# Eight-core four-layer kernel: value copies split around the feed-forward affine step on ScalarE, and q and k rotated by VectorE before ScalarE squares them

## The chip, the cores and the metric

The kernel runs on the 8 cores of one Trainium2 chip. Every core runs the same program; cores 0 to 3 share one die, cores 4 to 7 the other. The metric is the device time in microseconds (us) of the slowest core, from the first to the last instruction of the launch. Lower is better.

Each core has TensorE (PE, matrix products), VectorE (DVE), ScalarE (ACT), GpSimd (POOL) and SyncE (SP, which issues the DMAs here). Each takes its own instructions strictly in order and waits on semaphores for the others.

## What is computed

The reference chains four residual layers on an input of 2 batches x 2048 tokens x 128 features. The second of them, a six-deep windowed-attention transformer, is where nearly all of the time goes and where the change lies:

```python
def attn_layer(x, Wqkv, qs, ksc, Wo):
    qkv = x @ Wqkv
    q, k, v = jnp.split(qkv, 3, -1)            # 16 heads of 64
    q = l2norm(q) * qs
    k = l2norm(k) * ksc
    q = q * cos * scale + rotate_half(q) * sin * scale
    k = k * cos * inv + rotate_half(k) * sin * inv
    out = local_attention(q, k, v)             # windows of 32, each looks at itself and the one before
    return out.reshape(b, n, INNER) @ Wo

def ffn_layer(x, g, bln, W1, b1, W2, b2):
    xn = (x - mu) / jnp.sqrt(var + 1e-05) * g + bln
    a, gate = jnp.split(xn @ W1 + b1, 2, -1)
    return a * jax.nn.gelu(gate, approximate=False) @ W2 + b2

for i in range(6):
    x = attn_layer(shift_tokens(x), ...) + x
    x = ffn_layer(shift_tokens(x), ...) + x
```

`shift_tokens` moves the upper half of the features by one token. The two layers before and after (a retention layer, a full causal attention and a mixture of experts) are untouched by the change.

## The kernel before, in words

Every core carries a whole sequence of 2048 tokens through the first two layers, as 16 blocks of 128 tokens. The transformer is one software pipeline over 96 block-layers (`G = 6 * 16`); step `st` of the loop `for st in range(-3, G + 7)` does the attention of block-layer `st`, and beside it pieces of older and younger ones. Each engine has its own copy of that loop, with its own hand-written order inside a step: `att_scalar(st)` for ScalarE, `att_vector(st)` for VectorE, `att_pool(st)` for GpSimd, and for TensorE a list of calls at the end of the loop. Nothing reorders them; all waits are semaphore counts.

PSUM has eight banks of 512 columns, here as four pairs. `D01` takes the q projection, `D23` the k projection, `D45` turned q and then the scores, `D67` turned k, then the values, then the turned probabilities.

In a step `st`, in the order of TensorE:

- `turn_q(st)` (L1344) and `turn_k(st)` (L1355) transpose the rotated q and k of this block; ScalarE copies them out (L815, L827, L831).
- Feed-forward pieces of older blocks (L1387, L1391), then the mask, then `project_qk(st)` (L1452 for q into `D01`, L1463 for k into `D23`) for the block-layer three ahead.
- `scores(st, 0)` (L1480), `project_v(st, 0)` (L1496): values of the first 64 tokens into both banks of `D67`; `scores(st, 1)`; `project_v(st, 1)`: values of the other 64 tokens into the same two banks. Each of its two banks may only be written when ScalarE has copied the first values out of it (`v_copied`).
- `turn_p(st - 1, 0)` (L1508) transposes half of the last block's probabilities into the first bank of `D67`, which waits until the third of the four value copies of this step has read that bank; `ffn_late`; `turn_p(st - 1, 1)`, which waits for the fourth; in 8 steps of a layer a small fusing product of weights; `values(st - 1, 0)` (L1522), `ffn_up` (L1429), `values(st - 1, 1)`.

On ScalarE a step ends the copies of q and k, takes the exponential of the scores of block `st - 1` (L840), squares the fresh q and k (L846, L848; the squares are summed for the norm), applies the feed-forward affine step (L857), makes two shifted inputs (L788 and L789, twice: one for the feed-forward, one for the next layer's attention, and the second of them only while there is a next layer, up to step 85), and then copies the values (four times L878: both banks after `project_v(st, 0)`, both after `project_v(st, 1)`). The copies of the turned probabilities (L885) and the gelus (L794) follow.

On VectorE a step sums the exponentials (L1068, L1073), rotates q (L1124, L1128, both reading `D01`), rotates k (the same two lines, reading `D23`), takes the maximum of the scores and subtracts it (L1089, L1093), and sums the squares of the step before (L1021). Only one of ScalarE and VectorE reads a q or k pair of banks at a time: here ScalarE squares first, and VectorE rotates when `sqq` or `sqk` says so. GpSimd adds the two halves of each rotation (L694, L696), divides the exponentials (L690) and takes the inverse root (L686). SyncE moves pieces of the value windows between partitions (L590 to L593), eight DMAs in most steps, once the values of the block before have been used (`pvdone`); the value copies of the next step wait for their landing (`vwin`).

## Time and profile before

| | |
|---|---|
| device time, median of 3 runs | 2229.39 us |
| the 3 runs | 2211.57, 2229.39, 2421.03 us |
| span of the profiled execution, slowest core (7) | 2271.0 us |
| span of core 0 in the same execution | 2227.6 us |
| PE busy, share of the span | 2106.3 us, 93% |
| PEld (weight loads, beside PE) | 1292.9 us, 57% |
| ACT busy | 1649.7 us, 73% |
| DVE busy | 1600.3 us, 70% |
| POOL busy | 1289.8 us, 57% |

The profile is of one execution, and its page shows the slowest core. Busy time is the sum over an engine's instructions; for PE the ends are modelled, so that 93% busy does not mean 93% of its peak. In the profiled execution the cores of the first die took 2219.3 to 2227.6 us and those of the second 2253.6 to 2271.0 us, at a lower granted TensorE clock. The steps are read from core 0, whose span is within 2 us of the median of the runs.

### The profile page before, as it was taken

The numbers are of one execution on the slowest core, as the hardware profiler recorded it, in microseconds if no ns is written. First come the engines' busy times: TensorE is split into PE (matmuls) and PEld (weight loads), VectorE is DVE, ScalarE is ACT, GpSimd is POOL, SyncE is SP. The second block draws the span as 40 slices with busy tenths as digits, with TensorE's granted clock in tenths as the row PEclk, the third lists the DMA queues.
The fourth block names the chain that finished last, engine by engine and source line by source line (L and its number), as shares of the span: only waits on it lengthen the run. The fifth ranks groups of instructions, "written<-read, shape, count | busy, mean of one in ns | idle before, by whom it ended". The sixth has DMA issues, their size and how long they took to land.

```text
span 2271.0 us, 53494 instructions; the slowest of 8 cores (2219.3 to 2271.0 us)
## 1 busy us (share of the span) xinstructions
PE 2106.3 (93%) x21328; PEld 1292.9 (57%) x21328; DVE 1600.3 (70%) x2078; ACT 1649.7 (73%) x2855; POOL 1289.8 (57%) x570
## 2 busy tenths in 40 slices
PE   7889999999999999999999999999999998748989
PEld 4456666665666666666666666666656665513444
DVE  4787676677677777777777777777777883456613
ACT  2356777777788888888888888888888887212553
POOL 2686665565576776667777766677677771110000
PEclk7778888888899999999999999999999998667999
DMA  3022232222332232422324223242222222051200
GB/s 90 9 69 64 70 76 64 59 60 57 81 86 64 59 73 64 104 64 60 79 66 109 66 66 74 64 94 74 64 60 64 64 66 54 18 111 32 75 28 25
DMA packets 67246, 149.25 MB, mean 66 GB/s; under 512 B 16925, under 2 KB 33830, under 8 KB 66606
## 3 DMA queue, kind: packets, MB, share of 16 engines
q1 hardware_dynamic: 66042, 142.68, 26.2%
q10 hardware_dynamic: 960, 3.15, 0.8%
q8 instruction: 174, 2.85, 0.5%
q14 instruction: 70, 0.57, 0.1%
HBM read 44.38 MB, written 2.24 MB: 21 GB/s over the span
## 4 chain that ended last, share of the span: by engine, by line
PE 58%; ACT 23%; issue 12%; DVE 3%; POOL 2%; DMA 1%; SPq 0%; ACTq 0%; POOLq 0%; DVEq 0%
PE D L1496 10%; PE D L1522 9%; PE D L1429 7%; ACT kTb L827 6%; PE D L1344 4%; PE D L1508 4%; ACT L817 4%; PE D L1452 3%; PE D L1480 3%; PE D L1463 2%; ACT kTb L831 2%; ACT TOK L848 2%; ACT VBUF L878 2%; DVE mxw L1183 2%; ACT hh L840 2%
## 5 line engine op out<-in xcount | busy, mean ns | idle before, releaser
L686 POOL TENSOR_TENSOR rn<-ss,mhalf 128x33 f32<-128x33 f32 (+2 forms) x102 | 551.2, 5404 | 168.7 <-DVE ss L1023 155.3
L1496 PE MATMUL D<-WB,XN 128*64 128x512 f32 x1536 | 395.7, 637 | 53.9 <-ACT VBUF L878 53.9
L690 POOL TENSOR_TENSOR hh<-hh,rr 128x1024 f32<-128x1024 f32 x96 | 182.7, 1903 | 417.8 <-DVE rr L1073 417.8
L1068 DVE TENSOR_REDUCE rs<-hh 128x16 f32<-128x1024 f32 x96 | 117.1, 1220 | 350.4 <-ACT hh L840 350.4
L878 ACT ACTIVATE VBUF<-D 128x512 f32<-128x512 f32 x384 | 222.1, 597 | 150.7 <-PE D L1496 147.3
L1480 PEld LDWEIGHTS D<-kTb,qTb 128*32 128x32 f32 x6144 | 164.7, 113 | 169.6 <-issue 158.8
L1128 DVE TENSOR_TENSOR TOK<-D,wA 128x1024 f32<-128x1024 f32 x192 | 232.9, 1213 | 0.0
L1480 PE MATMUL D<-kTb,qTb 128*32 128x128 f32 x6144 | 218.5, 286 | 9.9 <-ACT kTb L831 9.9
L1496 PEld LDWEIGHTS D<-WB,XN 128*64 128x64 f32 x1536 | 103.0, 141 | 212.1 <-issue 194.7
L1021 DVE TENSOR_REDUCE ss<-TOK 128x32 f32<-128x2048 f32 x96 | 218.5, 2276 | 0.0
L1522 PE MATMUL D<-VBUF,PTb 128*32 128x128 f32 x6144 | 216.1, 284 | 0.0
L1452 PE MATMUL D<-WB,XN 128*128 128x512 f32 x384 | 204.6, 658 | 6.2 <-DVE TOK L1128 5.3
L827 ACT ACTIVATE kTb<-D 64x1024 f32<-64x1024 f32 x192 | 194.0, 1010 | 1.7 <-PE D L1355 0.6
L1463 PE MATMUL D<-WB,XN 128*128 128x512 f32 x384 | 193.2, 628 | 0.0
L1429 PE MATMUL D<-RK,w 128*128 128x128 f32 (+1 forms) x1152 | 178.5, 294 | 2.3 <-DVE ss L1051 1.4
L1522 PEld LDWEIGHTS D<-VBUF,PTb 128*32 128x32 f32 x6144 | 163.7, 113 | 26.9 <-issue 10.1
L694 POOL TENSOR_TENSOR XC<-XC,TOK 128x1024 f32<-128x1024 f32 x64 | 151.5, 2367 | 27.7 <-DVE TOK L1128 27.7
L1429 PEld LDWEIGHTS D<-RK,w 128*128 128x128 f32 (+1 forms) x1152 | 147.5, 188 | 23.4 <-issue 20.4
L1124 DVE TENSOR_TENSOR XC<-D,wA 128x1024 f32<-128x1024 f32 x128 | 152.3, 1190 | 6.9 <-ACT TOK L846 6.0
L696 POOL TENSOR_TENSOR XC<-XC,TOK 128x1024 f32<-128x1024 f32 x64 | 151.0, 2359 | 0.1
L815 ACT ACTIVATE qTb<-D 128x1024 f32<-128x1024 f32 x96 | 98.5, 1026 | 69.8 <-PE D L1344 69.8
L1508 PEld LDWEIGHTS D<-con,hh 128*128 128x128 f32 x768 | 89.1, 145 | 86.6 <-issue 81.8
(242 smaller groups left out, 4124.4 us busy)
## 6 DMA issues: line engine op xcount, KB each, us to landing
VBUF<-VBUF SPq DMA_DIRECT2D x756, 128.0 KB, 2.3
TAB<-tabs_dram SPq DMA_DIRECT2D x96, 128.0 KB, 2.4
FUSE<-watt_dram SPq DMA_DIRECT2D x24, 256.0 KB, 3.6
WB<-watt_dram SPq DMA_DIRECT2D x12, 512.0 KB, 6.3
WB<-ew_dram SPq DMA_DIRECT2D x1, 2048.0 KB
VBUF<-ew_dram SPq DMA_DIRECT2D x1, 2048.0 KB
w<-W_dram SPq DMA_DIRECT2D x6, 341.0 KB, 6.6
kparts_dram<-hh SPq DMA_DIRECT2D x12, 128.0 KB, 2.6
```

Of the source, the lines that this page charges most:

```text
L686: pool.tensor_tensor(rn[:, st % 2, lo:hi], ss[:, st % 2, lo:hi], mhalf[:, lo:hi], ALU.pow).then_inc(s["powed"], 1)
L690: pool.tensor_tensor(sh, sh, rr[:, :].unsqueeze(2).to_broadcast([P, HEADS, 64]), ALU.mult).then_inc(s["pnorm"], 1)
L827: m = act.activation(KT[st % 2][rows, :, h, WIN:WIN + P], D67[rows, :].rearrange("p (a n) -> p a n", a=PAIRS), ACT.Copy)
L878: act.activation(VW[st % 2][:, x, b * CH:(b + 1) * CH], PB[6 + b], ACT.Copy).then_inc(s["v_copied"], 1)
L1021: dve.tensor_reduce(sums, SQH.rearrange("p (a d) -> p a d", d=DH), AX.X, ALU.add).then_inc(s["reduced"], 1)
L1128: return dve.tensor_tensor(swapped.rearrange("p (a q d) -> p a q d", q=2, d=32), src[:, :].rearrange("p (a q d) -> p a q d", q=2, d=32)[:, ...
L1429: m = pe.matmul(D23[0:fn, UP_AT[a][f]:UP_AT[a][f] + P], W1S[(b // NB) % 2][:, a * FF + f0:a * FF + f0 + fn], XAB, start=True, stop=True)
L1452: m = pe.matmul(PB[x], xb, WQ[l % 2][:, x * CH:(x + 1) * CH], start=True, stop=True)
L1463: m = pe.matmul(PB[2 + x], xb, WK[l % 2][:, x * CH:(x + 1) * CH], start=True, stop=True)
L1480: m = pe.matmul(D45[32 * r:32 * r + 32, p * P:(p + 1) * P], qTb[:, p * P + 32 * r:p * P + 32 * r + 32], KT[g % 2][:, p, :, 32 * r:32 * r + ...
L1496: m = pe.matmul(PB[6 + b][64 * h:64 * h + 64, :], blk_cols(XN, n, 0, 64 * x, 64), WVO[l % 2][:, h, 4 * b:4 * b + 4, :], start=True, stop=True)
L1522: m = pe.matmul(D01[32 * r:32 * r + 32, 0:D], PTb[:, p * P + 32 * r:p * P + 32 * r + 32], VW[g % 2][:, WINDOW_OF[r], p * D:(p + 1) * D], s ...
```

## The change

Four things move, and no instruction that computes is added or taken away.

- On ScalarE the four value copies are split by a new helper `copy_v(g, x)`: the first two (x = 0) now stand right behind the square of q and ahead of the feed-forward affine step; the last two (x = 1) stay where all four stood. The waits on `pvdone` and `vwin` stand ahead of the first two.
- On ScalarE the square of k moves behind the affine step, and both squares now wait for VectorE's rotation (`rotq`, `rotk`) instead of the projection.
- On VectorE the rotation of q moves ahead of the sum of the exponentials and waits for the projection (`att_projq`) instead of for the square; the rotation of k stays behind the sum, and waits for `att_projk`.
- On TensorE every wait that says "this pair of banks has been read" now names the squares (`sqq`, `sqk`) instead of the rotations, since the squares are now last.

```diff
@@ -794,6 +794,12 @@
                 return act.activation(GLB[0:fn, f, :], D23[0:fn, UP_AT[1][f]:UP_AT[1][f] + P], ACT.Gelu,
                                       bias=FVS[(b // NB) % 2][0:fn, 5 + f:6 + f])
 
+            def copy_v(g, x):
+
+                for b in range(2):
+                    act.wait_ge(s["v_ready"], 4 * g + 2 * x + b + 1)
+                    act.activation(VW[g % 2][:, x, b * CH:(b + 1) * CH], PB[6 + b], ACT.Copy).then_inc(s["v_copied"], 1)
+
             def att_scalar(st):
 
                 ffn = ffn_of(st)
@@ -840,12 +846,16 @@
                     act.activation(sh, sh, ACT.Exp, scale=float(DH) ** 0.5).then_inc(s["exped"], 1)
                 if st + 3 < G:
                     g = st + 3
-                    act.wait_ge(s["att_projq"], g + 1)
+                    act.wait_ge(s["rotq"], g + 1)
                     if g >= 1:
                         act.wait_ge(s["reduced"], g)
                     act.activation(SQH[:, 0:1024], D01[:, :], ACT.Square).then_inc(s["sqq"], 1)
-                    act.wait_ge(s["att_projk"], g + 1)
-                    act.activation(SQH[:, 1024:2048], D23[:, :], ACT.Square).then_inc(s["sqk"], 1)
+                if 0 <= st < G:
+                    if st >= 2:
+                        act.wait_ge(s["pvdone"], st - 1)
+                    if st >= 1:
+                        act.wait_ge(s[f"vwin{(st - 1) % 2}"], windows_in(st - 1))
+                    copy_v(st, 0)
                 if "up" in ffn:
                     b = ffn["up"]
                     fv = FVS[(b // NB) % 2]
@@ -855,6 +865,9 @@
                     if b % NB == 0:
                         act.wait_ge(s[f"ffw_in{(b // NB) % 2}"], 48 * (b // NB // 2 + 1))
                     act.activation(XAB, XHB, ACT.Identity, scale=fv[:, 0:1], bias=fv[:, 1:2]).then_inc(s["affine"], 1)
+                if st + 3 < G:
+                    act.wait_ge(s["rotk"], st + 4)
+                    act.activation(SQH[:, 1024:2048], D23[:, :], ACT.Square).then_inc(s["sqk"], 1)
                 if "shift" in ffn:
                     b = ffn["shift"]
                     act.wait_ge(s["y_added"], b + 1)
@@ -867,15 +880,7 @@
                     act.wait_ge(s["v_ready"], 4 * b + 4)
                     shifted(blk_cols(XN, b % NB), b).then_inc(s["xs_ready"], 1)
                 if 0 <= st < G:
-                    g = st
-                    if g >= 2:
-                        act.wait_ge(s["pvdone"], g - 1)
-                    if g >= 1:
-                        act.wait_ge(s[f"vwin{(g - 1) % 2}"], windows_in(g - 1))
-                    for x in range(2):
-                        for b in range(2):
-                            act.wait_ge(s["v_ready"], 4 * g + 2 * x + b + 1)
-                            act.activation(VW[st % 2][:, x, b * CH:(b + 1) * CH], PB[6 + b], ACT.Copy).then_inc(s["v_copied"], 1)
+                    copy_v(st, 1)
                 if 0 <= st - 1 < G:
                     g = st - 1
                     if g >= 1:
@@ -1062,6 +1067,13 @@
                         c = b % NB - (NB - NC)
                         dve.wait_ge(s["layer_out"], b + 1)
                         dve.tensor_tensor(chunk(XR, c), chunk(XR, c), inner(XL, c), ALU.add).then_inc(s["x2_ready"], 1)
+                if st + 3 < G:
+                    g = st + 3
+                    dve.wait_ge(s["tabs_ready"], g + 1)
+                    dve.wait_ge(s["att_projq"], g + 1)
+                    if g >= 3:
+                        dve.wait_ge(s["turnq"], g - 2)
+                    rotate(M1Q[st % 3], M2[:, 0:1024], D01, 0, g, s["addq"]).then_inc(s["rotq"], 1)
                 if 0 <= st - 1 < G:
                     g = st - 1
                     dve.wait_ge(s["exped"], g + 1)
@@ -1073,12 +1085,7 @@
                     dve.reciprocal(rr[:, :], rs[:, :]).then_inc(s["recip"], 1)
                 if st + 3 < G:
                     g = st + 3
-                    dve.wait_ge(s["tabs_ready"], g + 1)
-                    dve.wait_ge(s["sqq"], g + 1)
-                    if g >= 3:
-                        dve.wait_ge(s["turnq"], g - 2)
-                    rotate(M1Q[st % 3], M2[:, 0:1024], D01, 0, g, s["addq"]).then_inc(s["rotq"], 1)
-                    dve.wait_ge(s["sqk"], g + 1)
+                    dve.wait_ge(s["att_projk"], g + 1)
                     if g >= 3:
                         dve.wait_ge(s["turnk"], g - 2)
                     rotate(M1K[st % 3], M2[:, 1024:2048], D23, 2, g, s["addk"]).then_inc(s["rotk"], 1)
@@ -1359,7 +1366,7 @@
 
                 pe.wait_ge(s["o_tok"], g + 1)
                 if g + 4 < G:
-                    pe.wait_ge(s["rotk"], g + 5)
+                    pe.wait_ge(s["sqk"], g + 5)
                 if g >= 4:
                     pe.wait_ge(s["hmul"], 3 * (g - 3))
                 pe.transpose(D23[:, 0:P], YTK[:, :], ident).then_inc(s["y_ready"], 1)
@@ -1369,7 +1376,7 @@
                 if fuse_of(st):
                     l, p = fuse_of(st)
                     pe.wait_ge(s["fuse_in"], 32 * (2 * l + p // 4 + 1))
-                    pe.wait_ge(s["rotq"], st + 4)
+                    pe.wait_ge(s["sqq"], st + 4)
                     fuse_pair(lambda h: D01[:, h * CH + FUSE_AT:h * CH + FUSE_AT + D], p).then_inc(s["fused"], 1)
 
             def ffn_early(st):
@@ -1395,7 +1402,6 @@
                 ffn = ffn_of(st)
                 if ffn and st + 3 < G:
                     pe.wait_ge(s["sqk"], st + 4)
-                    pe.wait_ge(s["rotk"], st + 4)
                 if "var" in ffn:
                     pe.wait_ge(s["eps_f"], ffn["var"] + 1)
                 if "down" in ffn:
@@ -1444,7 +1450,7 @@
                 if g >= 5:
                     pe.wait_ge(s["o_tok"], g - 4)
                 elif g >= 1:
-                    pe.wait_ge(s["rotq"], g)
+                    pe.wait_ge(s["sqq"], g)
                 if fuse_of(st - 1):
                     pe.wait_ge(s["fused_copied"], fused_by(st - 1))
                 xb = blk_cols(XN, n)
@@ -1454,7 +1460,7 @@
                 if g >= 5:
                     pe.wait_ge(s["y_added"], g - 4)
                 elif g >= 1:
-                    pe.wait_ge(s["rotk"], g)
+                    pe.wait_ge(s["sqk"], g)
                 if "var" in ffn:
                     pe.wait_ge(s["eps_f"], ffn["var"] + 1)
                 if "down" in ffn:
@@ -1511,7 +1517,7 @@
             def values(g, x):
 
                 if g + 4 < G:
-                    pe.wait_ge(s["rotq"], g + 5)
+                    pe.wait_ge(s["sqq"], g + 5)
                 elif g >= 1:
                     pe.wait_ge(s["o_tok"], g)
                 pe.wait_ge(s["v_copied"], 4 * g + 4)
```

ScalarE's rows in a full step, with the waits of each. `TOK<-D` are the squares (first q, then k), `VBUF<-D` the value copies, `RK<-hh,fvec` the affine step, `hh<-XL` and `XN<-XL` the shifted inputs. Before:

```order
L840 ACTIVATE hh<-hh 128x1024 [waits shifted]
L846 ACTIVATE TOK<-D 128x1024 [waits reduced,att_projq]
L848 ACTIVATE TOK<-D 128x1024 [waits att_projk]
L857 ACTIVATE RK<-hh,fvec 128x128 [waits up01,norm_f]
L788 ACTIVATE hh<-XL 64x128 [waits late3,y_added]
L789 ACTIVATE hh<-XL 64x128
L788 ACTIVATE XN<-XL 64x128 [waits v_ready,layer_out]
L789 ACTIVATE XN<-XL 64x128
L878 ACTIVATE VBUF<-D 128x512 [waits v_ready,vwin1,pvdone]
L878 ACTIVATE VBUF<-D 128x512 [waits v_ready] x3
```

The same stretch of the changed kernel:

```order
L846 ACTIVATE hh<-hh 128x1024 [waits shifted]
L852 ACTIVATE TOK<-D 128x1024 [waits reduced,rotq]
L801 ACTIVATE VBUF<-D 128x512 [waits v_ready,vwin1,pvdone]
L801 ACTIVATE VBUF<-D 128x512 [waits v_ready]
L867 ACTIVATE RK<-hh,fvec 128x128 [waits up01,norm_f]
L870 ACTIVATE TOK<-D 128x1024 [waits rotk]
L788 ACTIVATE hh<-XL 64x128 [waits late3,y_added]
L789 ACTIVATE hh<-XL 64x128
L788 ACTIVATE XN<-XL 64x128 [waits v_ready,layer_out]
L789 ACTIVATE XN<-XL 64x128
L801 ACTIVATE VBUF<-D 128x512 [waits v_ready] x2
```

Two value copies moved up past the affine step and the four shifts; the square of k moved down past two value copies and the affine step, and waits for VectorE.

VectorE's rows in a full step. `rs<-hh` and `rr<-rs` are the sum of the exponentials and its inverse, `XC<-D,wA` and `TOK<-D,wA` the two halves of a rotation, `mx<-D` the maximum of the scores. Before:

```order
L1068 TENSOR_REDUCE rs<-hh 128x16 [waits exped]
L1073 RECIPROCAL rr<-rs 128x16 [waits pnorm,summed]
L1124 TENSOR_TENSOR XC<-D,wA 128x1024 [waits turnq,sqq,tabs_ready]
L1128 TENSOR_TENSOR TOK<-D,wA 128x1024 [waits addq]
L1124 TENSOR_TENSOR XC<-D,wA 128x1024 [waits turnk,sqk]
L1128 TENSOR_TENSOR TOK<-D,wA 128x1024 [waits addk]
L1089 TENSOR_REDUCE mx<-D 128x16 [waits scored]
```

The same stretch of the changed kernel:

```order
L1131 TENSOR_TENSOR XC<-D,wA 128x1024 [waits turnq,att_projq,tabs_ready]
L1135 TENSOR_TENSOR TOK<-D,wA 128x1024 [waits addq]
L1080 TENSOR_REDUCE rs<-hh 128x16 [waits exped]
L1085 RECIPROCAL rr<-rs 128x16 [waits pnorm,summed]
L1131 TENSOR_TENSOR XC<-D,wA 128x1024 [waits turnk,att_projk]
L1135 TENSOR_TENSOR TOK<-D,wA 128x1024 [waits addk]
L1096 TENSOR_REDUCE mx<-D 128x16 [waits scored]
```

The two halves of q's rotation moved ahead of the sum; k's rotation kept its place behind it.

## Rows read from the trace of the kernel before

**Rows 1.** Cores of the profiled execution: span, mean granted TensorE clock
```profile
core 0: 2227.6 us, clock 0.951
core 7: 2271.0 us, clock 0.917
```

**Rows 2.** Core 0: stretch, length, busy PE, PEld, DVE, ACT, POOL, granted clock, DMA
```profile
131.00:291.00 160.00, 159.98 (x1585) 97.94 (x1584) 115.67 (x140) 116.28 (x202) 109.81 (x41) 0.83 0.31 74
291.00:1738.00 1447.00, 1380.70 (x15906) 886.04 (x15905) 1133.79 (x1482) 1248.81 (x2220) 1011.73 (x391) 1.00 0.31 73
```

**Rows 3.** Waits of core 0, 600 to 1600 us: total, times, longest
```profile
PE D L1496 <- ACT VBUF L878: 46.7, 54, 0.9
```

**Rows 4.** TensorE, core 0, one full step: start, us, line [idle before]
```profile
1010.44 1.09 PE L1344 MATMUL D<-con,XC 128*128 128x128 f32 x8
...
1013.56 1.98 PE L1452 MATMUL D<-WB,XN 128*128 128x512 f32 x4
...
1018.20 1.94 PE L1496 MATMUL D<-WB,XN 128*64 128x512 f32 x8
...
1022.02 1.94 PE L1496 MATMUL D<-WB,XN 128*64 128x512 f32 x8 [0.88 <-ACT VBUF L878]
...
1023.89 0.66 PE L1508 MATMUL D<-con,hh 128*128 128x128 f32 x4
...
1028.80 1.09 PE L1344 MATMUL D<-con,SQ 128*128 128x128 f32 x8
```

**Rows 5.** ScalarE, core 0, the same step
```profile
1017.77 1.03 ACT L846 ACTIVATE TOK<-D 128x1024 f32<-128x1024 f32 x1
...
1018.70 1.02 ACT L848 ACTIVATE TOK<-D 128x1024 f32<-128x1024 f32 x1
...
1019.60 0.49 ACT L857 ACTIVATE RK<-hh,fvec 128x128 f32<-128x128 f32 x1
...
1019.99 0.30 ACT L788 ACTIVATE hh<-XL 64x128 f32<-64x128 f32 x1
...
1021.28 1.09 ACT L878 ACTIVATE VBUF<-D 128x512 f32<-128x512 f32 x2
...
1023.14 0.60 ACT L878 ACTIVATE VBUF<-D 128x512 f32<-128x512 f32 x1 [0.77 <-PE D L1496]
```

**Rows 6.** VectorE, core 0, the same step
```profile
1017.78 1.22 DVE L1068 TENSOR_REDUCE rs<-hh 128x16 f32<-128x1024 f32 x1 [3.81 <-ACT hh L840]
...
1019.21 1.16 DVE L1124 TENSOR_TENSOR XC<-D,wA 128x1024 f32<-128x1024 f32 x1
...
1020.29 1.22 DVE L1128 TENSOR_TENSOR TOK<-D,wA 128x1024 f32<-128x1024 f32 x1
...
1022.55 1.21 DVE L1128 TENSOR_TENSOR TOK<-D,wA 128x1024 f32<-128x1024 f32 x1
```

**Rows 7.** Core 7, a step in its stretch of lower clock
```profile
469.96 2.39 PE L1452 MATMUL D<-WB,XN 128*128 128x512 f32 x4
...
473.78 1.22 DVE L1068 TENSOR_REDUCE rs<-hh 128x16 f32<-128x1024 f32 x1 [3.52 <-ACT hh L840]
...
475.57 2.33 PE L1496 MATMUL D<-WB,XN 128*64 128x512 f32 x8
...
481.29 0.75 PE L1508 MATMUL D<-con,hh 128*128 128x128 f32 x4
```

**Rows 8.** Core 0, a step of the last layer, without the second shifted input
```profile
1742.55 1.94 PE L1496 MATMUL D<-WB,XN 128*64 128x512 f32 x8 [0.22 <-ACT VBUF L878]
```

**Rows 9.** The last of the eight window DMAs of that step (issue), core 0
```profile
1033.61 0.59 SPq L593 DMA_DIRECT2D VBUF<-VBUF  x1
```

**Rows 10.** Time from issue to landing of the window DMAs, core 0
```profile
VBUF<-VBUF SPq DMA_DIRECT2D x756, 128.0 KB, 2.4
```

**Rows 11.** GpSimd's power and VectorE's first scaling, core 0, the next step
```profile
1028.64 5.67 POOL L686 TENSOR_TENSOR rn<-ss,mhalf 128x33 f32<-128x33 f32 x1 [1.68 <-DVE ss L1023]
...
1029.45 1.21 DVE L1032 TENSOR_TENSOR XC<-XC,rn 128x1024 f32<-128x1024 f32 x1
```

## The prediction, made before the changed kernel was run

> **What bounds the kernel now.** I read the spans of the cores first, then the busy time by stretch, then the waits, then one step in order of time on each engine.
>
> The cores differ only by the clock they were granted: core 0 took 2227.6 us, core 7 2271.0 us at a lower mean clock [rows 1]. Core 0 stands 1.8 us under the median of the runs (2229.39), so I take the steps from it and add the sum to the median; against the profiled execution's own slowest core I do it once more below. On core 0 the stretch from 291 to 1738 us ran at granted clock 1.00; in it PE is busy 1380.7 of 1447 us, ScalarE 1248.8, VectorE 1133.8 and GpSimd 1011.7 [rows 2]. These are some 78 steps of the 96. PE is nearly full, so a step can shrink only by PE's idle time. The waits name one worth talking of: PE waits 46.7 us in 54 steps, 0.87 each, ahead of `project_v(st, 1)` until ScalarE has copied the first values [rows 3]. In the step shown it is 0.88 us before the matmul at 1022.02 [rows 4].
>
> One step is 1028.80 - 1010.44 = 18.36 us, from one `turn_q` to the next [rows 4]. The loop that sets it goes turn_q, the ScalarE copies, the exponential (ended by 1017.75, since VectorE's sum of it, which waited for it, starts at 1017.78 [rows 6]), two squares, affine, four shifts, first value copy at 1021.28 [rows 5], PE at 1022.02. From a value copy's start to the PE product it frees is 1022.02 - 1021.28 = 0.74 us [rows 4, 5]. The third value copy starts at 1023.14 and `turn_p(st - 1, 0)` at 1023.89, 0.75 later [rows 4, 5]: PE is let go there in the very moment in which it is ready. That second gate has no slack now, and it is the one to watch.
>
> **The change, part by part, in absolute times of that step.** Everything up to the end of the exponential is as before: PE's order is the same, and ScalarE's and VectorE's rows ahead of it too.
>
> *q's rotation first.* The q projection starts at 1013.56 and takes 1.98 [rows 4], so `att_projq` stands at 1015.54. VectorE is free then: it sat idle 3.81 us before its sum at 1017.78 [rows 6]. A start at 1015.62 is my choice (0.08 after the product; the bounds are 0.03, what the sum shows behind the exponential, and 0.2). A rotation of a pair takes 1020.29 + 1.22 - 1019.21 = 2.30 us [rows 6]. So `rotq` comes at 1017.92. Cost beside what was idle: none. The sum of the exponentials follows at 1017.84 (VectorE starts the next instruction some 0.08 before the last one's end, as at 1019.21 + 1.16 and 1020.29), 0.06 later than now.
>
> *Square of q.* It starts at about 1017.98 in place of 1017.77, 0.21 late. That is covered: the next thing behind it waits for PE anyway.
>
> *First two value copies.* The first needs bank one of `project_v(st, 0)`, started at 1018.20. For `project_v(st, 1)` the copy starts 1023.14 - 1022.02 = 1.12 after the product [rows 4, 5], so here at 1019.32; the second when the 1.94 us product is through, at 1020.18 (0.04 behind it, my choice). Copy one is 1.96 us earlier than now. PE needs it done by 1022.02 - 0.88 = 1021.14: the wait of 0.88 us ends, and `project_v(st, 1)` runs from 1021.14 to 1023.01 (the 1.87 us from 1022.02 to 1023.89 [rows 4]).
>
> *Square of k, the new wait.* It now waits for k's rotation, which stands behind the sum of the exponentials. From the start of the sum to the start of the next rotation is 1019.21 - 1017.78 = 1.43 [rows 6], so k's rotation starts at 1019.27 and ends 2.30 later at 1021.57. A copy holds ScalarE 0.49 (two take 1.09, one 0.60), the affine step 0.39 (1019.99 - 1019.60) [rows 5], so ScalarE is done with copy two and the affine step at 1020.18 + 0.49 + 0.39 = 1021.06, and idles until about 1021.63. Now the square of k started at 1018.70 [rows 5].
>
> *What stands behind it.* In order on ScalarE: the four shifts, then the last two value copies, then the copies of the probabilities. A square costs 1019.60 - 1018.70 = 0.90, the four shifts 1021.28 - 1019.99 = 1.29 [rows 5]. So the third value copy starts at 1021.63 + 0.90 + 1.29 = 1023.82, where it is 1023.14 now. PE, ready at 1023.01, gets `turn_p(st - 1, 0)` at 1023.82 + 0.75 = 1024.57, against 1023.89: **+0.68 us**. From there to the next turn_q (4.91 us now [rows 4]) the order and PE's work are as before, and the maximum, subtraction and sum of squares on VectorE end earlier, which frees nobody. So the 0.88 us wait is gone and one of 1.56 stands a few instructions later.
>
> *In the slower stretch.* Core 7's step gives `att_projq` at 469.96 + 2.39 = 472.35, `rotq` at 474.73, the sum at 474.65 in place of 473.78, k rotated at 474.65 + 1.43 + 2.30 = 478.38 [rows 6, 7]. There the second value copy is later than that: product started at 475.57, through 2.33 later, copy at 477.94, then 0.49 and 0.39 more to 478.82. Square, shifts and 0.75 more: 481.76, against 481.29 [rows 7]: +0.47.
>
> *Tail and DMAs.* From step 86 on the second shifted input is gone; the old wait is 0.22 there instead of 0.88 [rows 8], so the new gate comes 0.65 earlier and the loss is about 0.45. The value copies' wait for the window DMAs moves up with them. The last of a step's DMAs is issued at 1033.61 [rows 9] and lands 2.4 later [rows 10], at 1036.0; the first value copy of the next step would start at 1019.32 + 18.36 = 1037.7 or later. 1.7 us of cover; without it, each us late is a us on the chain beyond 0.5.
>
> *Sum.* 76 steps at full clock with both shifts x 0.68 = 51.7; 7 steps x 0.45 = 3.2; the first ten, half of them at granted clock 0.83 [rows 2], about 3. Together 58. The last three steps project nothing and lose nothing. 2229.4 + 58 = **2287 us**. On core 7 the slower clock holds for some 24 steps: 61 x 0.68 + 3.2 + 19 x 0.47 = 54, 2271 to 2325. With the bounds on the start of the rotation and on ScalarE's start after VectorE (0.03 to 0.2 each) a step loses 0.55 to 0.95, in all 47 to 80 us.
>
> **A rule against the change.** VectorE's scaling of q, which reads two SBUF operands, started at 1029.45 inside GpSimd's power of 5.67 us from 1028.64 and took 1.21 [rows 11], as long as a rotation half that reads PSUM [rows 6]. So the two run side by side here.
>
> The Trainium skill, "SBUF — State Buffer", section "SBUF: two separate sides", says that a VectorE operation with two SBUF inputs and a GpSimd operation that reads SBUF share a port pair as an exclusive lock, and the later one blocks fully. This trace disagrees for this pair. By the row the overlap costs nothing, by the rule it costs what the fourth rival says.
>
> **The rivals.**
>
> *The tail of a step gives some back.* The 4.91 us from `turn_p` to turn_q may hide waits for ScalarE or VectorE that the modelled ends of PE cover. VectorE is some 3 us ahead there after the change. For it: PE busy is a model. Against it: the waits list no PE wait there. If 0.3 of 0.68 came back: 83 x 0.38 + 3 = 34, 2264 us.
>
> *The gate at `turn_p` doesn't bind, and the kernel is faster.* If the third value copy started at or before 1022.27, when its product is ready (1021.14 + 1.12), a step would be the full 0.88 shorter: 76 x 0.88 + 7 x 0.22 = 68, 2161 us. The point at which it decides is a start of the third copy at 1023.14, which needs k rotated by 1020.89, 0.68 earlier than worked out. Sum and rotation with their 1.43 + 2.30 us behind an exponential that ends at 1017.75 don't allow it, unless VectorE runs shorter than its rows.
>
> *The first value copies are held up and drag the rest.* If a window lands late or copy two slips by over 0.57 (1021.63 - 1021.06), ScalarE's whole row behind it slips. At 0.5 more per step: 58 + 42, 2329 us. For it: steps with big weight DMAs ahead of the windows; against it: 1.7 us of cover.
>
> *The lock.* Then VectorE's two scalings, now inside an earlier power, would wait for its end about 2.5 us and with them the sum that frees the bank of the next k projection (`y_added`) would be late by some 0.7 us a step, my estimate: 83 x 0.7 = 58 on top of the 58, 2345 us.
>
> **How the numbers follow.** Main 0.62, give-back 0.20, faster 0.08, held up 0.07, lock 0.03. The forecast is the main case, 2287 us, by itself 2276 to 2309. The range for 8 in 10 must take in most of the give-back and reach towards the held-up case: 2245 to 2322. A measurement of this kernel tells about 2% (44.6 us) from no change. Slower by over that: 0.56 of the main case (a loss of 0.55 a step is near the line), 0.10 of the others: 0.66. Within 2%: 0.06 of the main case, 0.19 of the give-back: 0.25. Faster: 0.09.
>
> **What would show it.** In the changed profile: no PE wait ahead of the second value product, and a wait of 1.3 to 1.8 us ahead of `turn_p(st - 1, 0)` put down to ScalarE's value copy; a ScalarE idle of about 0.5 ahead of the square of k, put down to VectorE's rotation; VectorE's idle ahead of the exponentials' sum split, the most of it now ahead of q's rotation and put down to PE; a step of 19.0 us. The prediction is wrong if the third value copy starts about 5.4 us after the end of the exponential, as now (1023.14 - 1017.75), and not 6.1 (1023.82 - 1017.75), or if the first two value copies wait for a DMA.

## The result, and the profile after

The changed kernel is slower: the ratio of its time to that of before is 1.0227, with a 95% interval of 1.0159 to 1.0295. A second set of runs gave 1.0236 (1.0187 to 1.0284). Its median is 2272.78 us over 4 runs (2267.89 to 2353.26). The medians of before can't be set beside it as they stand (2229.39 us over the three runs shown, 2325.21 with a fourth), because runs in which one die was held at a lower clock are among them; the ratio leaves those out. What it compares is 2267.89, 2270.79 and 2274.76 us, mean 2271.1, with 2211.57 and 2229.39, mean 2220.5: 51 us more. The forecast was 2287 us, range 2245 to 2322, slower by 58 us or 2.6%.

| | before | after |
|---|---|---|
| span of the slowest core, profiled execution | 2271.0 us | 2266.1 us |
| span of core 0 | 2227.6 us | 2256.3 us |
| PE busy, slowest core | 2106.3 us, 93% | 2013.7 us, 89% |
| ACT busy | 1649.7 us | 1655.2 us |
| DVE busy | 1600.3 us | 1643.2 us |

The slowest core of before had a lower clock (0.917) than that of the changed kernel (0.963), so the two columns of busy times can't be compared; I compare core 0 with core 0. Cores of the changed kernel, which answers to [rows 1]:

```profile
core 0: 2256.3 us, clock 0.967
...
core 7: 2263.1 us, clock 0.965
```

The waits of core 0 from 600 to 1600 us, total, times and longest, in the changed kernel. They answer to [rows 3]:

```profile
PE D L1514 <- ACT VBUF L801: 82.7, 52, 2.0
...
ACT TOK L870 <- DVE TOK L1135: 25.4, 52, 0.9
...
ACT TOK L852 <- DVE TOK L1135: 15.1, 52, 0.6
```

The wait of PE ahead of the second value product (L1496 then, L1502 now) is not in the changed kernel's list. In its place PE waits 82.7 / 52 = 1.59 us a step ahead of `turn_p(st - 1, 0)`, L1514. ScalarE waits 0.49 us a step for k's rotation (L870) and 0.29 for q's (L852), where it waited for neither.

TensorE in one full step of core 0, changed kernel, answering to [rows 4]:

```profile
1001.19 1.09 PE L1351 MATMUL D<-con,XC 128*128 128x128 f32 x8
...
1004.30 1.98 PE L1458 MATMUL D<-WB,XN 128*128 128x512 f32 x4
...
1011.82 1.94 PE L1502 MATMUL D<-WB,XN 128*64 128x512 f32 x8
...
1015.34 0.63 PE L1514 MATMUL D<-con,hh 128*128 128x128 f32 x4 [1.58 <-ACT VBUF L801]
...
1020.22 1.09 PE L1351 MATMUL D<-con,XC 128*128 128x128 f32 x8
```

ScalarE in the same step, answering to [rows 5]:

```profile
1008.76 1.02 ACT L852 ACTIVATE TOK<-D 128x1024 f32<-128x1024 f32 x1 [0.37 <-DVE TOK L1135]
...
1010.15 0.60 ACT L801 ACTIVATE VBUF<-D 128x512 f32<-128x512 f32 x1 [0.36 <-PE D L1502]
...
1012.38 1.02 ACT L870 ACTIVATE TOK<-D 128x1024 f32<-128x1024 f32 x1 [0.48 <-DVE TOK L1135]
...
1014.60 1.09 ACT L801 ACTIVATE VBUF<-D 128x512 f32<-128x512 f32 x2
```

VectorE in the same step, answering to [rows 6]:

```profile
1006.38 1.22 DVE L1131 TENSOR_TENSOR XC<-D,wA 128x1024 f32<-128x1024 f32 x1 [1.73 <-PE D L1458]
...
1007.52 1.21 DVE L1135 TENSOR_TENSOR TOK<-D,wA 128x1024 f32<-128x1024 f32 x1
...
1008.65 1.21 DVE L1080 TENSOR_REDUCE rs<-hh 128x16 f32<-128x1024 f32 x1
...
1011.14 1.21 DVE L1135 TENSOR_TENSOR TOK<-D,wA 128x1024 f32<-128x1024 f32 x1
```

Read from turn_q on, since that is where a step was counted from (1010.44 before, 1001.19 here):

| from the start of turn_q, us | before | forecast | measured |
|---|---|---|---|
| q rotated | | 7.48 | 7.54 |
| square of q starts | 7.33 | 7.54 | 7.57 |
| first value copy starts | 10.84 | 8.88 | 8.96 |
| k rotated | 13.32 | 11.13 | 11.16 |
| square of k starts | 8.26 | 11.19 | 11.19 |
| third value copy starts | 12.70 | 13.38 | 13.41 |
| `turn_p(st - 1, 0)` starts | 13.45 | 14.13 | 14.15 |
| next turn_q (the step) | 18.36 | 19.04 | 19.03 |

The step came out as worked. The rest of the time did not, and the difference lies outside those steps. The copy of turned q marks the steps: there are 96 of them, the first at 88.0 us before and at 95.2 now. The second and the eleventh, first of before:

```profile
112.56 1.02 ACT L815 ACTIVATE qTb<-D 128x1024 f32<-128x1024 f32 x1 [7.00 <-PE D L1344]
...
287.87 1.02 ACT L815 ACTIVATE qTb<-D 128x1024 f32<-128x1024 f32 x1 [0.71 <-PE D L1344]
```

and of the changed kernel:

```profile
110.01 1.02 ACT L821 ACTIVATE qTb<-D 128x1024 f32<-128x1024 f32 x1 [1.28 <-PE D L1351]
...
270.78 1.03 ACT L821 ACTIVATE qTb<-D 128x1024 f32<-128x1024 f32 x1 [0.72 <-PE D L1351]
```

The last copy starts at 1860.8 before and at 1899.3 now. That gives, on core 0:

| us | before | after | difference |
|---|---|---|---|
| up to the second copy | 112.6 | 110.0 | -2.6 |
| from there to the eleventh, nine steps | 175.3 | 160.8 | -14.5 |
| the other 85 steps (forecast: 51.7 + 3.2 = 54.9) | 1572.9 | 1628.5 | +55.6 |
| behind the last copy | 366.8 | 357.0 | -9.8 |

Together +28.7 us, the difference of the two spans of core 0. The first copy alone misleads: it comes 7.2 us later than before, but the step behind it is 9.7 us shorter, and the second copy is almost where it was. The last row is no more than what two cores of one execution differ by: 352.7 to 364.2 us behind the last copy in the changed kernel, 357.5 to 366.8 on cores 0 to 3 of before.

Core 0 of this pair shows a smaller loss (28.7 us) than the runs that the ratio compares: 51 us, by the interval 35 to 66. The 51 us rest on two runs of before that are 18 us apart.

The clock of the early steps is in the rows of the stretches (length, busy PE, PEld, DVE, ACT, POOL, granted clock), of the changed kernel, answering to [rows 2]:

```profile
90.00:130.00 40.00, 32.94 (x301) 17.43 (x300) 36.11 (x32) 25.45 (x34) 39.30 (x14) 0.87 0.20 47
130.00:291.00 161.00, 148.54 (x1767) 93.37 (x1766) 130.33 (x154) 126.59 (x223) 118.52 (x46) 1.00 0.33 82
```

Between 131 and 291 us before was granted 0.83 [rows 2]; the changed kernel had 1.00 from 130 to 291 us.

### The profile page after: what moved, and what is told of

Same layout as the page of the kernel before. It is cut to its first block, busy times and chain, and to the rows that moved or that the text cites. A ratio compares the mean times of both kernels' runs of the same rounds, so it can differ in the third digit from the quotient of the medians.

```text
span 2266.1 us, 53480 instructions; the slowest of 8 cores (2256.3 to 2266.1 us)
## 1 busy us (share of the span) xinstructions
PE 2013.7 (89%) x21317; PEld 1236.0 (55%) x21328; DVE 1643.2 (73%) x2078; ACT 1655.2 (73%) x2855; POOL 1283.0 (57%) x570
## 4 chain that ended last, share of the span: by engine, by line
PE 53%; DVE 26%; issue 9%; ACT 8%; DMA 2%; POOL 1%; SPq 0%; DVEq 0%; ACTq 0%; POOLq 0%
DVE TOK L1135 9%; PE D L1528 8%; PE D L1458 8%; DVE XC L1131 7%; PE D L1435 6%; DVE rs L1080 5%; PE D L1514 4%; PE D L1351 4%; PE D L1362 3%; PE D L1394 3%; ACT VBUF L801 2%; DVE SQ L1131 2%; DVE gl L1131 2%; DVE mxw L1190 2%; PE D L1636 2%
## 5 line engine op out<-in xcount | busy, mean ns | idle before, releaser
L1502 PE MATMUL D<-WB,XN 128*64 128x512 f32 x1536 | 376.1, 611 | 0.0
L1486 PEld LDWEIGHTS D<-kTb,qTb 128*32 128x32 f32 x6144 | 158.4, 111 | 161.0 <-issue 149.2
L1514 PE MATMUL D<-con,hh 128*128 128x128 f32 x768 | 118.8, 278 | 142.7 <-ACT VBUF L801 138.0
L1125 DVE SCALAR_TENSOR_TENSOR hh<-D,fvec,hh 128x128 f32<-128x128 f32 (+1 forms) x288 | 91.8, 346 | 210.1 <-ACT RK L907 114.5
L1486 PE MATMUL D<-kTb,qTb 128*32 128x128 f32 x6144 | 210.4, 278 | 10.2 <-ACT kTb L837 10.2
L1528 PE MATMUL D<-VBUF,PTb 128*32 128x128 f32 x6144 | 207.5, 276 | 0.7 <-ACT PTb L890 0.6
L1514 PEld LDWEIGHTS D<-con,hh 128*128 128x128 f32 x768 | 86.0, 142 | 223.7 <-issue 218.8
L1458 PE MATMUL D<-WB,XN 128*128 128x512 f32 x384 | 195.5, 633 | 5.9 <-ACT TOK L852 5.1
L1469 PE MATMUL D<-WB,XN 128*128 128x512 f32 x384 | 181.4, 595 | 0.4 <-ACT TOK L870 0.4
L1502 PEld LDWEIGHTS D<-WB,XN 128*64 128x64 f32 x1536 | 93.9, 137 | 150.0 <-issue 150.0
L1435 PE MATMUL D<-RK,w 128*128 128x128 f32 (+1 forms) x1152 | 172.3, 287 | 2.3 <-DVE ss L1056 1.4
L1528 PEld LDWEIGHTS D<-VBUF,PTb 128*32 128x32 f32 x6144 | 157.0, 110 | 26.4 <-issue 10.4
```

Of the source, the lines that this page charges most:

```text
L1435: m = pe.matmul(D23[0:fn, UP_AT[a][f]:UP_AT[a][f] + P], W1S[(b // NB) % 2][:, a * FF + f0:a * FF + f0 + fn], XAB, start=True, stop=True)
L1458: m = pe.matmul(PB[x], xb, WQ[l % 2][:, x * CH:(x + 1) * CH], start=True, stop=True)
L1486: m = pe.matmul(D45[32 * r:32 * r + 32, p * P:(p + 1) * P], qTb[:, p * P + 32 * r:p * P + 32 * r + 32], KT[g % 2][:, p, :, 32 * r:32 * r + ...
L1502: m = pe.matmul(PB[6 + b][64 * h:64 * h + 64, :], blk_cols(XN, n, 0, 64 * x, 64), WVO[l % 2][:, h, 4 * b:4 * b + 4, :], start=True, stop=True)
L1514: m = pe.transpose(D67[:, p * P:(p + 1) * P], SH[g % 2][:, p * P:(p + 1) * P], ident)
L1528: m = pe.matmul(D01[32 * r:32 * r + 32, 0:D], PTb[:, p * P + 32 * r:p * P + 32 * r + 32], VW[g % 2][:, WINDOW_OF[r], p * D:(p + 1) * D], s ...
```

## The experiments

The question has two halves: whether the 0.67 us a step come from the place where k's rotation and square now stand, as forecast, or from the split of the value copies; and why the early steps gave something back.

**The changed kernel again.**

> The changed kernel once more, beside the others. Theory (the square of k waits for k's rotation, and the third value copy behind it frees the bank for turn_p 0.67 us late): a step of 19.0 us on core 0, a TensorE wait of 1.58 us ahead of turn_p(st - 1, 0), none ahead of the second value product, ratio to before 1.02 to 1.03. Rival (part of the slowdown or of what was given back comes from the granted clock): the first ten steps differ from run to run with the granted clock of the stretch from 90 to 300 us, in both kernels alike.

Ratio 1.0236 (1.0187 to 1.0284). The clock differed between the cores of its profiled execution. Two cores from 190 to 260 us (same columns as before), core 2 and then core 4:

```profile
190.00:260.00 70.00, 65.25 (x765) 42.36 (x765) 53.40 (x71) 58.73 (x105) 45.16 (x18) 1.00 0.32 78
```

```profile
190.00:260.00 70.00, 69.17 (x693) 42.88 (x694) 49.25 (x63) 50.81 (x90) 41.67 (x17) 0.81 0.22 52
```

From the second to the eleventh copy of turned q core 2 took 160.8 us and core 4 176.3. In the first profile of the same kernel, both at 1.00, they took 160.8 and 160.9. So the lower clock costs 15.5 us there, and the 14.5 us between before and the changed kernel are of that size. At the lower clock throughout, the two kernels are near each other: 177.7 us on core 7 of before, 179.0 on core 0 here.

Core 0 was at 0.81 up to 661 us. One step there, `turn_q` to `turn_q`, and one of core 7 of before at its lower clock:

```profile
470.67 1.27 PE L1351 MATMUL D<-con,XC 128*128 128x128 f32 x8
...
486.18 0.72 PE L1514 MATMUL D<-con,hh 128*128 128x128 f32 x4 [0.42 <-ACT VBUF L801]
...
491.95 1.27 PE L1351 MATMUL D<-con,XC 128*128 128x128 f32 x8
```

```profile
466.26 1.27 PE L1344 MATMUL D<-con,XC 128*128 128x128 f32 x8
...
487.09 1.28 PE L1344 MATMUL D<-con,XC 128*128 128x128 f32 x8
```

21.28 against 20.83 us: 0.45 more, where the prediction had 0.47 for the slower stretch. Behind 661 us a step is 19.03 us again. What a step costs at a given clock is steady; the clock of the early steps is not. The three runs of this set that the ratio compares have a mean of 2288.4 us against 2235.8 of before, 53 us more, and in each of them the slowest core is one with a mean clock of 0.952 or less: the metric shows a core on which the early gain is missing.

**The split alone.** ScalarE's and VectorE's order of before, but the first two value copies ahead of the affine step:

```diff
                     act.activation(SQH[:, 1024:2048], D23[:, :], ACT.Square).then_inc(s["sqk"], 1)
+                if 0 <= st < G:
+                    if st >= 2:
+                        act.wait_ge(s["pvdone"], st - 1)
+                    if st >= 1:
+                        act.wait_ge(s[f"vwin{(st - 1) % 2}"], windows_in(st - 1))
+                    copy_v(st, 0)
...
                 if 0 <= st < G:
+                    copy_v(st, 1)
```

> One part of the change alone: the value copies are split as in the changed kernel (two ahead of the affine step), but ScalarE squares both pairs first and VectorE rotates second, as before. Theory (the new wait on the rotation is the whole loss, the split alone is a gain): the third value copy starts at its product, turn_p(st - 1, 0) 0.8 us earlier than before, then 0.4 of it is lost again to the wait of ffn_late for k's rotation, which ends where it did; a step of about 17.95 us, 83 x 0.4 = 33 us faster than before, ratio 0.985. Rival (the split itself costs, because the affine step and the shifts come later): a step of 18.4 us or more, ratio 1.00 or above.

Ratio 0.9846 (0.9793 to 0.9899). TensorE's and VectorE's rows of one step on core 0:

```profile
1002.82 1.94 PE L1500 MATMUL D<-WB,XN 128*64 128x512 f32 x8
...
1004.29 1.21 DVE L1132 TENSOR_TENSOR TOK<-D,wA 128x1024 f32<-128x1024 f32 x1
...
1004.84 0.63 PE L1512 MATMUL D<-con,hh 128*128 128x128 f32 x4
...
1005.60 0.64 PE L1433 MATMUL D<-RK,w 128*85 128x128 f32 x4
...
1010.05 1.09 PE L1348 MATMUL D<-con,SQ 128*128 128x128 f32 x8
...
1027.91 1.09 PE L1348 MATMUL D<-con,XC 128*128 128x128 f32 x8
```

A step is 1027.91 - 1010.05 = 17.86 us. There is no wait left at the value product or at L1512. The next gate can be read from the times, though no wait names it, so it is argued and not shown: `ffn_late` (L1433) starts 0.76 us behind L1512, where in the changed kernel it is 0.47, and k's rotation ends at 1004.29 + 1.21 = 1005.50. The split alone is a gain of 0.5 us a step, so the loss of the change comes in with its other half.

**The rotation order alone.** The changed kernel, with all four value copies back behind the shifts:

```diff
-                if 0 <= st < G:
-                    if st >= 2:
-                        act.wait_ge(s["pvdone"], st - 1)
-                    if st >= 1:
-                        act.wait_ge(s[f"vwin{(st - 1) % 2}"], windows_in(st - 1))
-                    copy_v(st, 0)
...
+                    for x in range(2):
+                        for b in range(2):
+                            act.wait_ge(s["v_ready"], 4 * g + 2 * x + b + 1)
+                            act.activation(VW[st % 2][:, x, b * CH:(b + 1) * CH], PB[6 + b], ACT.Copy).then_inc(s["v_copied"], 1)
```

> The other part alone: q and k are rotated by VectorE first and squared by ScalarE second, all four value copies stand behind the shifts as before. Theory (the square of k is the late one): it starts near 3.9 us after the exponential, all four value copies stand behind it, and the first one starts 2.5 us later than before, which holds the second value product: a step of about 20.9 us, 83 x 2.5 = 210 us slower, ratio 1.09. Rival (the rotation order costs nothing, the split costs): a step of 18.4 us, ratio 1.00.

Median 2693.3 us; its two lowest runs, 2657 and 2669 us, against 2230 to 2242 of before are a ratio of 1.19 (worked out from these runs, without an interval), twice the loss expected. TensorE's rows of one step, core 0, and then the stretches around them (same columns as before):

```profile
1092.52 1.94 PE L1504 MATMUL D<-WB,XN 128*64 128x512 f32 x8
...
1098.92 3.68 PE L1504 MATMUL D<-WB,XN 128*64 128x512 f32 x8 [3.45 <-ACT VBUF L885]
```

```profile
1092.00:1098.00 6.00, 3.47 (x64) 1.62 (x52) 5.93 (x7) 3.46 (x8) 4.20 (x3) 1.00 0.01 3
1098.00:1105.00 7.00, 6.08 (x20) 3.32 (x21) 3.00 (x3) 3.67 (x7) 6.88 (x4) 0.51 0.00 0
```

The wait is 3.45 us, 2.57 more than the 0.88 of before, as worked out (2.5). What was not worked out stands behind it: TensorE had been idle from 1095.5 us on (it had been at granted clock 1.00), and comes back from that wait at 0.51, the 1.2 GHz level; the same product takes 3.68 in place of 1.94 us. That is repeated in nearly every step, whose lengths are 22 to 24 us instead of the 20.9 expected. The direction and the gate are the theory's; the price was short by the clock.

**The mixed order.** Value copies split; q as in the change, k as before, and ScalarE squares k ahead of q. TensorE waits for `sqq` on q's banks and `rotk` on k's, VectorE's sum of squares waits for `sqq`:

```diff
-                    act.wait_ge(s["rotq"], g + 1)
+                    act.wait_ge(s["att_projk"], g + 1)
                     if g >= 1:
                         act.wait_ge(s["reduced"], g)
-                    act.activation(SQH[:, 0:1024], D01[:, :], ACT.Square).then_inc(s["sqq"], 1)
+                    act.activation(SQH[:, 1024:2048], D23[:, :], ACT.Square).then_inc(s["sqk"], 1)
+                    act.wait_ge(s["rotq"], g + 1)
+                    act.activation(SQH[:, 0:1024], D01[:, :], ACT.Square).then_inc(s["sqq"], 1)
...
-                    dve.wait_ge(s["att_projk"], g + 1)
+                    dve.wait_ge(s["sqk"], g + 1)
```

> Value copies split; q rotated by VectorE first and squared by ScalarE second, k squared by ScalarE first and rotated by VectorE second, ScalarE squaring k ahead of q. Nobody waits for the other's late half. Theory: neither the wait ahead of the second value product nor that ahead of turn_p remains beyond 0.1 us, k's rotation ends 2.2 us earlier than before and ffn_late doesn't wait: a step of 17.5 to 17.7 us, about 62 us faster than before, ratio 0.972. Rival (TensorE's order of the rest hides other waits): a step of 17.9 us or more, no better than the split alone.

Ratio 0.9600 (0.9538 to 0.9662), the lowest of all kernels here: 2141 and 2151 us, 4% below before and 6% below the changed kernel. Turn_q starts of one step, core 0, and the stretch of steps at full clock:

```profile
990.98 1.09 PE L1350 MATMUL D<-con,XC 128*128 128x128 f32 x8
...
1008.51 1.09 PE L1350 MATMUL D<-con,XC 128*128 128x128 f32 x8
```

```profile
265.00:1700.00 1435.00, 1428.46 (x16512) 912.28 (x16511) 1225.48 (x1541) 1291.76 (x2295) 1046.21 (x406) 1.00 0.32 76
```

A step is 1008.51 - 990.98 = 17.53 us and PE is busy 99.5% of the stretch; no PE wait is among those listed from 600 to 1600 us. The step is as expected. The whole is 1.2 points better than expected. On core 0 the 85 steps are 66 us shorter than before, about what was foretold (62), and the nine steps between the second and the eleventh copy 25 us (150.1 against 175.3), in a stretch without the lower clock, where [rows 2] have 0.83.

**The change with the second shifted input behind the value copies.** Only these lines move, from ahead of `copy_v(st, 1)` to behind it:

```diff
                 if 0 <= st < G:
                     copy_v(st, 1)
+                if "down" in ffn and ffn["down"] + NB < G:
+                    b = ffn["down"]
+                    act.wait_ge(s["layer_out"], b + 1)
+                    act.wait_ge(s["v_ready"], 4 * b + 4)
+                    shifted(blk_cols(XN, b % NB), b).then_inc(s["xs_ready"], 1)
```

> The changed kernel with the second shifted input (the next layer's, two copies, 0.65 us) moved behind the last two value copies; nothing else. Theory (the third value copy is late because of what stands between k's square and it): it starts 0.65 us earlier in every step up to 85, turn_p(st - 1, 0) with it, the wait ahead of turn_p falls from 1.58 to 0.93 us and a step from 19.03 to 18.4 us, 76 x 0.65 = 49 us less than the changed kernel, ratio to before about 1.00. Rival (turn_p waits for something else and the copy only came last): a step stays at 19.0 us, ratio 1.023.

Ratio 0.9987 (0.9959 to 1.0014). TensorE, core 0:

```profile
1009.38 1.09 PE L1351 MATMUL D<-con,XC 128*128 128x128 f32 x8
...
1022.88 0.63 PE L1514 MATMUL D<-con,hh 128*128 128x128 f32 x4 [0.93 <-ACT VBUF L801]
...
1027.76 1.09 PE L1351 MATMUL D<-con,SQ 128*128 128x128 f32 x8
```

The wait fell from 1.58 to 0.93, the step from 19.03 to 18.38: the 0.65 us taken out between k's square and the third value copy came off one for one. The ratio is 1.00 and not below, as the wait that is left (0.93 us) is about as long as that of before (0.88).

**The change with k rotated ahead of the sum.** VectorE's rotation of k (with its waits) moves from behind `rr<-rs` to right behind q's:

```diff
                     rotate(M1Q[st % 3], M2[:, 0:1024], D01, 0, g, s["addq"]).then_inc(s["rotq"], 1)
+                if st + 3 < G:
+                    g = st + 3
+                    dve.wait_ge(s["att_projk"], g + 1)
+                    if g >= 3:
+                        dve.wait_ge(s["turnk"], g - 2)
+                    rotate(M1K[st % 3], M2[:, 1024:2048], D23, 2, g, s["addk"]).then_inc(s["rotk"], 1)
                 if 0 <= st - 1 < G:
```

> The changed kernel with VectorE's rotation of k moved ahead of the sum of the exponentials, right behind the rotation of q. Theory (the square of k waits because the sum, 1.4 us, stands ahead of k's rotation): k is rotated 1.4 us earlier, the square starts behind the affine step without a wait, 0.55 us earlier, and turn_p too: the wait ahead of it is about 1.0 us, a step 18.5 us, 83 x 0.55 = 46 us less than the changed kernel, ratio to before about 1.00. Rival (GpSimd's division of the exponentials, which waits for the sum, is now what turn_p waits for): a step of 18.7 us or more.

Ratio 1.0009 (0.9982 to 1.0037). Core 0:

```profile
993.91 1.09 PE L1351 MATMUL D<-con,XC 128*128 128x128 f32 x8
...
1002.51 1.21 DVE L1135 TENSOR_TENSOR TOK<-D,wA 128x1024 f32<-128x1024 f32 x1
...
1004.53 1.01 ACT L870 ACTIVATE TOK<-D 128x1024 f32<-128x1024 f32 x1
...
1007.47 0.63 PE L1514 MATMUL D<-con,hh 128*128 128x128 f32 x4 [0.99 <-ACT VBUF L801]
...
1012.35 1.09 PE L1351 MATMUL D<-con,SQ 128*128 128x128 f32 x8
```

k is rotated at 1003.72, and its square starts 0.8 us later without a wait: the wait at the gate shrank by 0.59 us, from 1.58 to 0.99, and the step is 18.44. The two experiments show both links of the forecast chain, from k's rotation to k's square, and from k's square over the shifts to the third value copy.

**The mixed order with the second shifted input late.** The same five lines as in the late-shift experiment above, moved in the mixed order.

> The mixed order (value copies split, q rotated first, k squared first) with the second shifted input moved behind the last two value copies. Theory (in the mixed order TensorE itself is the bound, without a wait left in a step): a step stays at 17.5 us, time within 0.5% of the mixed order, ratio to before 0.955 to 0.975. Rival (the third value copy still holds TensorE by 0.1 us or more): a step of 17.4 us or less, 8 us or more below the mixed order.

Ratio 0.9665 (0.9618 to 0.9712), inside the range expected, but the step was neither 17.5 nor 17.4 us: it is 17.75 us in the steps without a fusing product, 0.22 longer than in the mixed order, and 17.83 in those with one, 0.12 shorter. The wait of TensorE, 600 to 1600 us, and one of them:

```profile
PE D L1528 <- ACT PTb L889: 8.0, 29, 0.3
```

```profile
1003.97 1.08 PE L1528 MATMUL D<-VBUF,PTb 128*32 128x128 f32 x32 [0.27 <-ACT PTb L889]
```

The two shifted copies now stand ahead of the copy of the turned probabilities, which `values(st - 1, 0)` waits for, in 29 of the 56 steps listed. In the changed kernel there was a 1.6 us wait to hide them in; in the mixed order there is none. But this costs little: the 85 steps together are 5 us longer than in the mixed order (1511.8 against 1506.7). Most of the 17.5 us between the two profiles of core 0 is ahead of them, 14.0 us up to the eleventh copy, and there this execution was granted 0.81 from 108 to 190 us on all cores and the one of the mixed order 1.00. So the difference between the two ratios says little about the shifted copies.

**The order of before in the first ten steps only.** Steps up to 9 have the squares first and four value copies together; TensorE waits for square and rotation both:

```diff
+                    act.wait_ge(s["att_projq" if st < OLD else "rotq"], g + 1)
...
+                    if st < OLD:
+                        act.wait_ge(s["att_projk"], g + 1)
+                        act.activation(SQH[:, 1024:2048], D23[:, :], ACT.Square).then_inc(s["sqk"], 1)
...
+                    dve.wait_ge(s["att_projk"] if st >= OLD else s["sqk"], g + 1)
```

> The changed kernel with the order of before (both squares first, both rotations second, four value copies together) in the steps up to 9, and its own order from step 10 on. TensorE waits for square and rotation both. Theory A (the lower granted clock of the first ten steps belongs to the order of before): the stretch at granted clock 0.81 from about 100 to 250 us is there again in all fast runs, and the time is 15 to 25 us above the changed kernel, ratio about 1.03. Theory B (whether the clock is lowered there differs from run to run whatever the order): granted clock and time of the first ten steps as in the changed kernel, ratio 1.02 to 1.025.

Ratio 1.0267 (1.0241 to 1.0293). The stretch of lower clock is there, on core 0:

```profile
110.00:270.00 160.00, 156.58 (x1544) 95.19 (x1544) 118.60 (x133) 109.20 (x184) 116.17 (x45) 0.80 0.26 63
```

It lasts some 160 us on six cores and some 70 on cores 6 and 7. The ten steps of core 0 take 197.9 us, against 199.8 before and 175.6 in the changed kernel, so they are again those of before. Up to the eleventh copy core 0 takes 290.9 us, 20 more than the changed kernel (270.8), and the 15 to 25 us foretold by theory A are met there. In the ratio only 0.3 points (7 us) are left against the second set of the changed kernel, whose slowest cores had the lower clock too, and 0.4 against the first, whose ratio is uncertain by 0.7 either way.

The granted clocks of the other runs bear this out. In the profiles a core without the lower clock in the early steps, and with none later, has a mean clock of 0.96 or more, one with it 0.956 or less. (The rotation order alone is left out, as its clock falls in nearly every step.) Over all cores of all the runs that the ratios compare:

| kernel | order in the early steps | cores with a mean clock of 0.96 or more |
|---|---|---|
| before, the two later sets | squares first | 0 of 128 |
| split alone | squares first | 0 of 24 |
| order of before in the first steps | squares first | 0 of 24 |
| changed kernel, first and second set | q rotated first | 24 of 24, 12 of 24 |
| late shifted input | q rotated first | 33 of 56 |
| k ahead | q rotated first | 58 of 80 |
| mixed order, and with the late input | q rotated first | 9 of 16, 12 of 24 |

With the squares first the lower clock came always, with q rotated first in less than half of the cases (it was missing in 148 of 224). That speaks for theory A on the order, and for theory B among the kernels that rotate q first. What in the order, or in the execution, decides stays open.

## Why the prediction was right, and where it was not

The mechanism and the price of a step were right; one term of the sum failed, the one for the first ten steps.

- *PE's wait ahead of the second value product ends.* Right: 0.88 us a step before [rows 3, 4], none after.
- *k's square waits for k's rotation, and the third value copy frees turn_p late.* Right in each link, within 0.08 us in the table above, and shown by two experiments that take one link out each.
- *+0.68 us a step.* Measured 19.03 - 18.36 = 0.67. The 85 steps from the eleventh copy on cost 55.6 us, where 54.9 was worked out. In the slower stretch +0.47 was worked out and 0.45 measured.
- *The first ten steps lose about 3 us.* This step failed. It took the granted clock of 0.83 in [rows 2] as given for the changed kernel too. Its profile shows 1.00 there, and core 0 is 17.1 us ahead at the eleventh copy (270.8 against 287.9), 14.5 of it in the nine steps before; cores of one kernel at 1.00 and 0.81 differ by 15.5 there. With the lower clock in both kernels the nine steps do lose a little, 1.3 us, so it is the clock, and not the work of these steps, that the term had wrong. The term is the largest part of the 29 us by which the forecast was too long for core 0. The same assumption stands in core 7's sum, 24 steps at the lower clock; the first profile of the changed kernel had none on any core, the second had them on cores 0 and 1.
- *What is behind the last step is unchanged.* Measured 9.8 us less on core 0, which the spread among the cores of one execution covers; its cause stays open.
- *Added to the median.* The 58 us were added to 2229.39, while the runs of before that the ratio compares have a mean of 2220.5. Of the 16 us between 2287 and 2271.1, 9 are this, and 7 the loss itself, 51 us against 58. That the whole came out so near is in part luck: by the table for core 0, without its last row, the loss with the lower clock gone is 38.5 us, and against the 2229.39 us run of before alone it is 42.
- *Give-back of part of the loss in a step's tail.* Did not happen: 1020.22 - 1015.34 = 4.88 us from `turn_p` to turn_q, 4.91 before [rows 4].
- *First value copies held up by window DMAs.* No: the first waits 0.36 us in the step shown, put down to PE L1502, and no wait of a value copy from 600 to 1600 us is put down to a DMA.
- *The lock.* In the changed kernel GpSimd's power and VectorE's scaling overlap again, the scaling nearly three microseconds into the power:

```profile
1017.56 5.67 POOL L686 TENSOR_TENSOR rn<-ss,mhalf 128x33 f32<-128x33 f32 x1
...
1020.50 1.22 DVE L1037 TENSOR_TENSOR SQ<-SQ,rn 128x1024 f32<-128x1024 f32 x1
```

It takes 1.22 us, as long as a rotation half. The Trainium skill, "SBUF — State Buffer", section "SBUF: two separate sides", describes an exclusive lock between such a pair; by it, as an estimate, the scaling would have been held back some 2.7 us, to the end of the power at 1023.23. This trace disagrees for the power, as [rows 11] did. The trace of before agrees with the rule for another GpSimd instruction, which the prediction did not look at: in the start of the pipeline the scaling of k met GpSimd's addition, which reads two SBUF operands:

```profile
85.65 3.42 POOL L696 TENSOR_TENSOR XC<-XC,TOK 128x1024 f32<-128x1024 f32 x1
...
86.77 3.37 DVE L1035 TENSOR_TENSOR XC<-XC,rn 128x1024 f32<-128x1024 f32 x1
```

The scaling ended at 90.14, 1.07 us behind the end of the addition. From 300 to 1700 us no scaling meets an addition on core 0, so this costs nothing in a full step. That it is part of the 9.7 us by which the step behind the first copy was longer before is likely, and not shown.

- *The faster side.* The rival needed k rotated by 0.68 us earlier. That was the right place to look: with k rotated 1.4 us earlier, or the second shifted input out of the way, the step is back at that of before, and the mixed order, where neither engine waits for the other's second turn, gets 0.83 of the 0.88 us.

## What to carry to other kernels

When work is reordered to end a wait, look for the next gate that the same engine opens in the same step, and count its slack. Here it was zero: moving the two value copies ahead gained 0.5 us by itself, and the later square of k, which stands ahead of that gate, turned the gain into a loss. When two engines have to take turns on two banks, let each start with a different bank: one order for both makes one of them idle while the other works through the pair. And count the cost of a stall not only by its length: after the longest stall here TensorE ran at half clock for the next 7 us.

## What the runs showed of the hardware that I had not expected

A TensorE wait of 1.58 us in every step left the granted clock at 1.00. After one of 3.45 us it was 0.51 for some 7 us, and a product of 1.94 us took 3.68; the loss was twice that of the wait alone.

The lower clock (0.81) in the early part of the pipeline went with the kernel's order as well as with the execution: with the squares first every core of every profile had it, for some 70 us or longer, and the mean clocks of all their other runs fit that; with q rotated first it was missing in 148 of 224 cases. It is worth 15.5 us over nine steps between cores of one execution, and a clock read from one profile is a poor constant for the next kernel.

A VectorE instruction with two SBUF operands took 3.37 us instead of 1.21 beside GpSimd's addition, and 1.21 us inside GpSimd's power.
